# A two-block transformer layer on 8 cores: the feed-forward part cut into groups of 4, 2 and 2 sequences, with new orders on all engines

### What does this kernel compute?

```python
x = x + _L0_xattn_ref(_layernorm(x, axis=-1), ctx_1024, ctx_1024, ...)   # gated cell, 8 heads
x = x + _L0_ffn_ref(_layernorm(x, axis=-1), w1, conv_w, conv_b, w2)
# the cell
log_D = log_fg_mat + ig[:, None, :]                 # cumulated log-sigmoid gates, causal mask
D_mat = jnp.exp(log_D - max_log_D)
C = qk * D_mat
normalizer = jnp.maximum(jnp.abs(C.sum(axis=-1, keepdims=True)), jnp.exp(-max_log_D))
h = jnp.einsum('hst,htd->hsd', C / (normalizer + EPS), vh)          # then a layer norm
# the feed-forward part
h = bit_linear(x, w1)                               # activations rounded per token, weights to -1, 0, 1
h = depthwise_conv1d(h.transpose(0, 2, 1), conv_w, conv_b)          # 3 taps along the tokens
h = jax.nn.silu(h.transpose(0, 2, 1))
return bit_linear(h, w2)
```

### What was edited?

The feed-forward groups hold 4, 2 and 2 sequences instead of 4 and 4: 24 chunks, 8 of them 512 and 16 of them 256 columns wide. Within a group all first halves of the hidden width are turned before the second ones, and largest magnitudes are taken for a pair of sequences. The right tap of chunks 1, 3 and 5 of each group is the scalar engine's and GpSimd's. The copy and sum of the gate weights move from VectorE to GpSimd, their placing from VectorE to the scalar engine. The second layer norm delivers values scaled by 1024, so that a pair's scales take two VectorE operations instead of three. The order lists of TensorE, the scalar engine, GpSimd and VectorE are new throughout; the diff shows two stretches of the scalar engine's and the end of VectorE's. The weight sums stand behind the second pair of decays instead of ahead of and between the first. TensorE's ten filler matmuls (`stream`) stand in other places. VectorE normalises the first four input sequences before it takes the statistics of the others. The last six output sums use the banks by a new rule.

```diff
-        out_bank = [b_cell[:, 0:D], b_cell[:, D:2 * D], b_cell[:, 0:D], b_cell[:, D:2 * D],
-                    b_cell[:, 0:D], hid_bank[0][:, 0:D], hid_bank[1][:, 0:D], hid_bank[2][:, 0:D]]
+        LATE = 6
+        out_bank = [b_cell[:, n % 2 * D:(n % 2 + 1) * D] for n in range(LATE)]
+        out_bank += [hid_bank[n % 2][:, 0:D] for n in range(LATE, B)]
...
-        POOL_RIGHT = (1, 3, 5, 9, 11, 13)
-        DVE_RIGHT = [n for n in range(GROUPS * HC) if n not in POOL_RIGHT]
+        FFN = ((0, 1, 2, 3), (4, 5), (6, 7))
+        POOL_CHUNKS = ((1, 3, 5), (1, 3, 5), (1, 3, 5))
+        POOL_RIGHT = [HC * q + c for q in range(len(FFN)) for c in POOL_CHUNKS[q]]
+        DVE_RIGHT = [n for n in range(len(FFN) * HC) if n not in POOL_RIGHT]
+        TURNS = [(i, half) for seqs in FFN for half in range(2) for i in seqs]
+        MAXIMA = [(i // 2, half) for seqs in FFN for half in range(2) for i in seqs[::2]]
+
+        def tokens(q):
+
+            at = FFN[q][0] % SEQS * S
+            return FFN[q][0] // SEQS, slice(at, at + len(FFN[q]) * S)
+
+        def chunk(q, c):
+
+            g, at = tokens(q)
+            return hid[:, g, c, at]
+
+        def chunk_bank(q, c):
+
+            return hid_bank[(HC * q + c) % 3][:, 0:len(FFN[q]) * S]
+
+        def by_seq(ap):
+
+            return ap.rearrange("p (b s) -> p b s", s=S)
...
-            def hidden(n):
-
-                g, c = n // HC, n % HC
+            def hidden(q, c):
+
+                n = HC * q + c
+                g, at = tokens(q)
                 if c == 0:
                     pe.wait_ge(w_ev, 4)
-                    pe.wait_ge(xt_ready, SEQS * g + SEQS)
+                    pe.wait_ge(xt_ready, FFN[q][-1] + 1)
                 if n >= 3:
                     pe.wait_ge(left_done, n - 2)
                     if n - 3 in DVE_RIGHT:
@@ -493,26 +518,28 @@
                 elif n == 2:
                     pe.wait_ge(cmat_ready, 2 * B)
                 for k in range(2 * KC):
-                    mm = pe.matmul(hid_bank[n % 3], w1t[:, k % KC, c * P:(c + 1) * P], xt[:, g, k, :],
+                    mm = pe.matmul(chunk_bank(q, c), w1t[:, k % KC, c * P:(c + 1) * P], xt[:, g, k, at],
                                    start=k == 0, stop=k == 2 * KC - 1)
                 mm.then_inc(hid_psum, 1)
...
-            def turn_hidden(q, i):
-
-                g, half = q // 2, q % 2
-                t = SEQS * q + i
-                if i == 0:
-                    pe.wait_ge(right_done, len([n for n in DVE_RIGHT if n < 4 * q + 4]))
-                    pe.wait_ge(right_added, len([n for n in POOL_RIGHT if n < 4 * q + 4]))
+            def turn_hidden(i, half):
+
+                t = TURNS.index((i, half))
+                q = next(k for k in range(len(FFN)) if i in FFN[k])
+                last = HC * q + HC // 2 * (half + 1)
+                if i == FFN[q][0]:
+                    pe.wait_ge(right_done, len([n for n in DVE_RIGHT if n < last]))
+                    pe.wait_ge(right_added, len([n for n in POOL_RIGHT if n < last]))
                 if t >= 2:
                     pe.wait_ge(silu_done, t - 1)
                 elif t:
                     pe.wait_ge(decayed, 2 * B)
                 else:
                     pe.wait_ge(cmat_ready, 2 * B)
+                at = i % SEQS * S
                 for k in range(HC // 2):
                     mm = pe.transpose(tok_bank[t % 2][:, k * P:(k + 1) * P],
-                                      hid[:, g, HC // 2 * half + k, i * S:(i + 1) * S], ident_f[:])
+                                      hid[:, i // SEQS, HC // 2 * half + k, at:at + S], ident_f[:])
                 mm.then_inc(tok_psum, 1)
...
-                elif n > 4:
-                    pe.wait_ge(left_done, GROUPS * HC)
+                elif n >= LATE:
+                    pe.wait_ge(left_done, len(FFN) * HC)
                     pe.wait_ge(right_done, len(DVE_RIGHT))
+                first, second = n < LATE and n % 2 == 0, n < LATE and n % 2 == 1
                 for c in range(HC):
                     mm = pe.matmul(out_bank[n], hq[:, c, i * S:(i + 1) * S], w2t[:, c, :],
-                                   start=c == 0 and n not in (1, 3), stop=c == HC - 1 and n not in (0, 2))
+                                   start=c == 0 and not second, stop=c == HC - 1 and not first)
                 mm.then_inc(ffn_psum, 1)
...
+            def place_gate_weights():
+
+                act.wait_ge(gate_tr, 1)
+                act.wait_ge(cleared, 1)
+                for k in range(2):
+                    at = (k + 1) * GROWS - HEADS
+                    ins = act.activation(gate_wt[:, :, at:at + HEADS],
+                                         b_cell[:, 0:2 * KC * GATES].rearrange("p (c k h) -> p c k h", c=2 * KC, k=2)[:, :, k],
+                                         ACT.Copy)
+                ins.then_inc(gate_ev, 1)
...
-            def middle_tap(n):
-
-                g, c = n // HC, n % HC
+            def middle_tap(q, c):
+
+                n = HC * q + c
                 act.wait_ge(hid_psum, n + 1)
                 if n == 0:
                     act.wait_ge(tap_ready, 1)
-                if n == HC:
+                if c == 0 and FFN[q][0] == SEQS:
                     act.wait_ge(w_tr, 8)
-                act.activation(hid[:, g, c, :], hid_bank[n % 3], ACT.Identity, bias=conv_bias[:, c:c + 1],
+                act.activation(chunk(q, c), chunk_bank(q, c), ACT.Identity, bias=conv_bias[:, c:c + 1],
                                scale=tap[:, c, 1:2]).then_inc(mid_tap, 1)
 
-            def right_part(n):
-
-                k = POOL_RIGHT.index(n)
+            def right_part(q, c):
+
+                k = POOL_RIGHT.index(HC * q + c)
                 if k >= 2:
                     act.wait_ge(right_added, k - 1)
-                act.activation(right[:, k % 2, :], hid_bank[n % 3], ACT.Copy,
-                               scale=tap[:, n % HC, 2:3]).then_inc(right_ready, 1)
-
-            def silu(q, i):
-
-                half = q % 2
-                t = SEQS * q + i
+                act.activation(right[:, k % 2, 0:len(FFN[q]) * S], chunk_bank(q, c), ACT.Copy,
+                               scale=tap[:, c, 2:3]).then_inc(right_ready, 1)
+
+            def silu(i, half):
+
+                t = TURNS.index((i, half))
                 act.wait_ge(tok_psum, t + 1)
-                if q == 2:
-                    act.wait_ge(back_psum, 2 * i + 2)
-                act.activation(tok[:, i, half * HID // 2:(half + 1) * HID // 2], tok_bank[t % 2],
+                if half == 0 and i >= SEQS:
+                    act.wait_ge(back_psum, 2 * (i - SEQS) + 2)
+                act.activation(tok[:, i % SEQS, half * HID // 2:(half + 1) * HID // 2], tok_bank[t % 2],
                                ACT.Silu).then_inc(silu_done, 1)
...
-            sum_weights(0)
+            spread_heads(3)
             floor_of(0)
-            sum_weights(1)
+            spread_heads(4)
             decays(0, 0)
             decays(0, 1)
-            sum_weights(2)
             log_sigmoid(1)
             decays(1, 0)
             decays(1, 1)
-            spread_heads(2)
-            floor_of(1)
-            spread_heads(3)
+            sum_weights(0)
+            sum_weights(1)
+            sum_weights(2)
             decays(2, 0)
             decays(2, 1)
-            spread_heads(4)
+            spread_heads(5)
             decays(3, 0)
+            spread_heads(6)
             decays(3, 1)
...
+            middle_tap(0, 1)
+            middle_tap(0, 2)
+            right_part(0, 1)
             quantise_mid(4)
             quantise_mid(5)
-            middle_tap(1)
+            middle_tap(0, 3)
             high(4)
+            right_part(0, 3)
             high(5)
-            right_part(1)
...
+            def gate_weights():
+
+                pool.wait_ge(gate_in, 16 * N_GATE)
+                pool.tensor_copy(gate_qc[:, 0:D], gate_raw[:, 0:D])
+
+                pool.tensor_tensor(gate_qc[:, D:2 * D], gate_raw[:, D:2 * D], gate_raw[:, 2 * D:],
+                                   ALU.add).then_inc(gate_q, 1)
+
+            def rstd(mv, ve, rs, lo, n, unit=1.0):
+
+                step(pool.tensor_scalar(ve[:, lo:lo + n], mv[:, lo:lo + n, 1], LN_EPS, unit ** -2, ALU.add, ALU.mult))
                 return pool.tensor_tensor(rs[:, lo:lo + n], ve[:, lo:lo + n], half_neg[:, 0:n], ALU.pow)
...
-            def add_right(n):
-
+            def add_right(q, c):
+
+                n = HC * q + c
...
-                dve.wait_ge(mid_step, 3 * p + k + 1)
+                dve.wait_ge(mid_step, 2 * p + k + 1)
                 if k == 0:
-                    dve.tensor_scalar(deq3[:, lo:hi], mx3[:, lo:hi], TINY, XSCALE / 127.0, ALU.max,
+                    dve.tensor_scalar(deq3[:, lo:hi], mx3[:, lo:hi], TINY * XSCALE, 1.0 / 127.0, ALU.max,
                                       ALU.mult).then_inc(mid_step, 1)
-                elif k == 1:
```

(273 more changed lines are left out.)

296 lines of the change are left out of this document (107 added, 189 removed).

### Where does the old version spend its time?

One profiled execution on the slowest core, in us unless ns is written; L12 is line 12 of the kernel. 1 busy time (PEld: TensorE's weight loads), 2 busy tenths in 40 slices (PEclk: granted clock), 3 DMA queues, 4 the chain that ended last, 5 costly groups with the idle time before them and its releaser, 6 DMA issues.

```text
span 117.9 us, 2007 instructions; the slowest of 8 cores (115.7 to 117.9 us)
## 1 busy us (share of the span) xinstructions
PE 99.4 (84%) x638; PEld 71.0 (60%) x642; DVE 90.5 (77%) x237; ACT 93.4 (79%) x172; POOL 52.6 (45%) x92
## 2 busy tenths in 40 slices
PE   0829877999999998799999995878697999995990
PEld 0718756675748656468768651334454778974980
DVE  1562905865799999799789979997999979999231
ACT  0995087999999999868949868989999899963640
POOL 7809044000006276949846722871604695008600
PEclk9999999999999999999999999999999999999999
DMA  1988997200000000000000000000000000020222
GB/s 13 261 214 197 267 320 181 43 1 3 3 4 3 3 1 6 0 0 3 0 0 6 0 3 0 0 0 0 0 0 0 6 0 0 3 89 0 89 94 89
DMA packets 7186, 5.60 MB, mean 48 GB/s; under 512 B 2680, under 2 KB 6904, under 8 KB 7176
## 3 DMA queue, kind: packets, MB, share of 16 engines
q1 hardware_dynamic: 7072, 5.43, 17.0%
q10 hardware_dynamic: 104, 0.05, 0.4%
HBM read 4.39 MB, written 1.05 MB: 46 GB/s over the span
## 4 chain that ended last, share of the span: by engine, by line
DVE 28%; ACT 22%; PE 17%; DMA 12%; POOL 11%; issue 7%; SPq 1%; DVEq 0%; POOLq 0%; ACTq 0%
DMA ctx_rows<-in_ctx 12%; PE bank L531 5%; ACT decay L790 4%; DVE mx L1381 4%; POOL rs L1031 4%; ACT q_heads L739 4%; ACT tok L764 3%; DVE hid L1365 3%; ACT xn L795 3%; DVE cmat L1254 3%; PE hidden L496 2%; DVE hid L1374 2%; DVE mid L1313 2%; PE bank L463 2%; POOL off L1064 2%
## 5 line engine op out<-in xcount | busy, mean ns | idle before, releaser
L463 PEld LDWEIGHTS bank<-vals,cmat 128*128 128x128 f32 x128 | 15.3, 192 | 2.9 <-issue 2.4
L1030 POOL TENSOR_SCALAR ve<-mv 128x1 f32<-128x1 f32 (+2 forms) x14 | 3.5, 248 | 29.5 <-DVE mv L1298 27.9
L449 PE MATMUL score<-q_heads,qk 128*128 128x512 f32 x32 | 16.3, 606 | 0.4 <-DVE cmat L1254 0.3
L463 PE MATMUL bank<-vals,cmat 128*128 128x33 f32 x128 | 15.1, 273 | 0.1
L1084 POOL TENSOR_SCALAR tok<-tok,q 128x1024 f32<-128x1024 f32 x8 | 8.9, 1124 | 13.2 <-DVE q L1392 13.2
L739 ACT ACTIVATE q_heads<-qk 32x256 f32<-32x256 f32 x32 | 13.2, 411 | 0.4
L850 ACT ACTIVATE hq<-bank 128x512 f16<-128x512 f32 x16 | 9.1, 603 | 4.3 <-PE bank L531 4.3
L496 PE MATMUL hidden<-xt,w1t 128*128 128x512 f16 x44 | 11.0, 379 | 1.7 <-DVE hid L1374 1.4
L1031 POOL TENSOR_TENSOR rs<-ve,half_neg 128x1 f32<-128x1 f32 (+2 forms) x14 | 11.0, 789 | 1.2
L1254 DVE SCALAR_TENSOR_TENSOR cmat<-score,decay 128x512 f32<-128x512 f32 x16 | 10.5, 674 | 0.5 <-PE score L449 0.5
L531 PE MATMUL bank<-ident_f,tok 128*128 128x128 f32 x64 | 8.9, 274 | 1.2 <-POOL tok L1084 0.8
(11 more groups left out here) (156 smaller groups left out, 257.8 us busy)
## 6 DMA issues: line engine op xcount, KB each, us to landing
x_in<-in_x SPq DMA_DIRECT2D x2, 512.0 KB, 7.8
ctx_rows<-in_ctx SPq DMA_DIRECT2D x2, 512.0 KB, 10.8
hid<-in_w SPq DMA_DIRECT2D x1, 1024.0 KB, 16.6
hid<-in_w SPq DMA_DIRECT2D x2, 512.0 KB, 14.0
out<-mid SPq DMA_DIRECT2D x2, 256.0 KB, 2.8
out<-mid SPq DMA_DIRECT2D x4, 128.0 KB, 1.7
keys<-parts SPq DMA_DIRECT2D x18, 2.0 KB
ln_row<-in_ln_scale SPq DMA_DIRECT2D x1, 128.0 KB, 5.9
```

What stands on the lines that cost most here:

```text
L449: pe.matmul(b_score[:, c, :], qk[:, i, KC + c, :], q_heads[:, i % RING, c].rearrange("p r s -> p (r s)"), start=True, stop=True).then_inc( ...
L463: mm = pe.matmul(b_cell[:, CELL * h:CELL * (h + 1)], cmat[:, i % 2, h // HALF, h % HALF, :], vals[:, i, h, :], start=True, stop=True)
```

### How long did it take before?

| profiled execution | value |
|---|---|
| device time | 119.65 us |
| span of the slowest core | 117.9 us (cores 115.7 to 117.9) |
| granted TensorE clock | 1.00 |
| TensorE busy | 99.4 us, 84% |
| VectorE (DVE) busy | 90.5 us, 77% |
| scalar engine (ACT) busy | 93.4 us, 79% |
| GpSimd (POOL) busy | 52.6 us, 45% |
| longest single transfer wait in the chain | 13.85 us (context rows) |

### What happened to the run time?

The edit cost 0.67% of the run time.

The changed kernel takes 120.31 us (median of 20 runs, 119.47 to 121.23), the kernel before 119.66 us (20 runs, 118.70 to 122.23) in the same comparison. The ratio is 1.0067, 95% interval 1.0041 to 1.0094: slower by two thirds of a per cent, where 119.1 us had been forecast. The ratios and intervals of this document leave out runs that lie over 1.5% above the fastest of the same kernel, so they differ a little from the quotients of the medians. The profiled execution took 119.61 us.

The account below looks back on a forecast made before the run. The scalar engine and VectorE were taken to bound the kernel in turns, TensorE only the last ten microseconds. Gains less added work gave 3.6 us at best; a third, 1.2 us, was counted: 119.1 us, between 116.2 and 121.5.

Parts of the forecast that it names:

- TensorE streams as many columns as before.: In the narrower chunks, TensorE's column count was claimed unchanged; no TensorE cost for them entered the sum.
- the scalar engine's added work: Slow case: added work where the scalar engine has little free time, early start lost, last SiLU 3 us later; 121.8 us; slower: 0.23.
- The cells were to start about 3 us earlier: Ahead of the first decays: 2.00 us of weight sums and a third sum go behind them, cells start about 3 us earlier.
- The narrow chunks' cost.: Feed-forward chunks: scalar engine 3.2 us more for centre taps, 4 us with three right parts; VectorE's split taps 2.9 us more.
- 2.5 us of the added work: Of the scalar engine's 4 us added work, about 2.5 should fall into its idle time at 50 to 75 us.
- The tail, 1.5 us.: After the last SiLU: sequences 4 and 5 quantised earlier, taking away a 1.2 us wait and one turn; 1.5 us saved.
- The sum.: All terms: 3 + 0.6 + 1.5 + 2.5 - 4 = 3.6 us at best, a third counted on: 1.2 us.
- 0.6 us of scales: VectorE's three small operations per pair become two, saving about 0.6 us in all.

### Why was the prediction wrong?

The forecast was 119.1 us, faster by 1.2 us than the 120.29 us known then; measured were 120.31 us against 119.66, a ratio of 1.0067.

**The main cause is TensorE's clock.** Three filler matmuls, which exist to keep TensorE's clock up, wait until VectorE has written the last cell's rows, because their target bank holds that cell. In VectorE's new order those rows stand behind taps of the first chunks, and are written at 74.1 us instead of 69.7. So TensorE stands idle for 2.1 to 2.3 us between 71 and 75 us, with a turn and a chunk behind the fillers. On three cores of the profiled execution the granted clock is then 0.50 (1.2 GHz instead of 2.4) for a little over 3 us, and 108 of 160 core executions of the 20 runs have the same mean clock as those three. With the fillers writing to a free bank, and nothing else altered, the changed kernel took 118.17 us, ratio 0.9906 (0.9876 to 0.9936), and no core lost its clock. With the wait kept and TensorE kept busy ahead of it by ten more fillers, it took 118.81 us, again with no fall. So 1.5 us are the clock, 0.6 us the wait, and without both the change is a gain of 0.9%.

**"TensorE streams as many columns as before."** This is the step that failed: with it the forecast put TensorE's part of the cost at nothing, where the runs showed 2.1 us. It was true of the columns and said nothing of when TensorE waits. Both halves can be read in the code: the fillers' function waits for the last cell's rows (also in the kernel before), and the new order of VectorE, which the printed diff does not show, places those rows behind five taps. The prediction's range, to 121.5 us, held the time, but its reason for a slow outcome was another: the scalar engine's added work.

**The cells were to start about 3 us earlier, since the weight sums leave the chain ahead of the first decays.** This term, the largest gain of the sum, had the wrong sign. The first decays, which begin the cells on the scalar engine, came 2.4 us later (27.97 against 25.54 on the mean of the cores). Two weight sums, 3.0 us, left the stretch ahead of them, but three spreads of heads (the scalar engine's layout of the heads for later cells) of 1.7 us each came in; two of them stand in the printed diff. Nor does the first pair of decays alone carry the end: with it moved ahead of those spreads, and the second pair thereby 4.0 us later, TensorE ended 3.9 us later on a core at full clock, and with falls of the clock on most cores the kernel took 127.40 us. The stretch from the first decay to the first centre tap shrank, 42.7 to 39.4 us; 1.6 of these 3.3 us come with the new feed-forward orders, which put off a part of the last cell's work until after the first taps (with the old ones behind the new front it is 41.0). With that front and the old feed-forward orders the kernel took 119.06 us, ratio 0.9981 (0.9954 to 1.0007): the front alone gives nothing that can be measured, since its first decay comes 2.8 us later and the way from there to TensorE's end is 2.7 us shorter.

**The narrow chunks' cost.** Estimated were 4 us more for the scalar engine and 2.9 us for VectorE; only the first entered the sum. The single durations were right: 586 ns for a centre tap of 256 elements against the 590 used, 473 ns for a left tap against 480. Taken by themselves, the scalar engine's centre taps and right parts went from 16.6 to 19.8 us, 3.2 us more and not 4. One reason is that operations in a row overlap: the 24 centre taps last 15.5 us in sum and keep the engine busy for 14.7. VectorE's taps went from 21.5 to 23.3 us, 1.8 us more. With all other work the scalar engine's busy time rose by 2.4 us (93.4 to 95.8), and VectorE's not at all (90.5 to 90.3). The forecast further let 2.5 us of the added work fall into the scalar engine's idle time at 50 to 75 us. It could not, for the narrow taps come behind the eight wide ones, the first of them at 79.3 us (core 7). On a core with full clock the feed-forward stretch grew by 1.8 us, 35.8 to 37.6; without the filler's wait by 1.1 us. The page "ScalarE: Activation LUTs" of the Trainium skill, section "What ACT_TABLE_LOAD costs", gives an operation with immediate operands 186 ns plus 0.833 ns per element, and 93 ns more for each operand that is a column of scales or biases. The centre tap has two such operands. An estimate by that page gives 585 ns at 256 and 798 at 512 elements; the trace has 586 and 772, so the first agrees and the second lies 3% below it.

**The tail, 1.5 us.** Right: from the last SiLU to TensorE's end 9.8 us became 8.4.

**The sum.** The effects that had been counted came to -1.2 us, a third of a best case of 3.6 us. With the fillers freed the kernel is faster by 1.1 us (0.9%; 1.45 us between the medians of all runs). That agreement is luck. In the traces it is made of 3.7 us gained from the first decay to TensorE's end (88.4 to 84.7), of which the forecast knew the tail and 0.6 us of scales, less 2.6 us lost ahead of the first decay (25.5 to 28.1), where it had counted 3 us of gain.

### What carries over to other kernels?

A matmul that is only there to keep the clock up must depend on nothing that can be late: give it a bank that is free, and look again at what it waits for whenever another engine's order changes. Read the granted clock in narrow windows and for all cores before explaining a slower run by work; a busy share of 100% at half clock looks like a full engine (here 10.00 of 10 us at a granted clock of 0.52). And in a list of calls per engine, an item moved forward is paid by those that it passes; here the second pair of decays paid, and the rest of the kernel with it. So follow at least two rounds of the pipeline, not the first.

### What did the runs show of the hardware that had not been expected?

A single stretch of 2.06 to 2.29 us without a matmul was enough for the granted clock to fall to 0.50, but not always: core 7 waited 2.06 us and kept 1.00, core 5 waited 2.06 us in the same execution and read 0.985. Over 20 runs the mean clock was 0.985 or 0.986 in 108 of 160 cases, on changing cores. Waits of 1.4 us at the same place in the kernel before left the clock at 1.00 in its profiled execution. But that kernel is not free of falls: in 25 of its runs, 8 of 200 core executions have a mean clock of 0.984 or 0.986, and a mean span of 119.2 us against 116.6. Where in the kernel they fell, no trace shows. In the three kernels whose profiles show no wait of over 1.11 us from 55 us on (the fillers in a free bank, the ten extra fillers, the old feed-forward groups) no core fell below a mean of 0.996, in 240 core executions.

A fall of a little over 3 us costs a core 1.6 us between the first decay and TensorE's end (87.0 against 85.4). With eight cores it always reached the kernel's time: in all 20 runs the slowest core was one of those affected. A fall can also last longer: with the spreads moved ahead of the second decays, two cores stayed at 0.50 for about 10 us after waits of 1.27 and 2.19 us, and lost 5.0 us (95.4 against 90.4), where four others with the same waits lost 1.6 and two lost nothing.
